# Four banks for gate and up, DMA transposes of three more activations, and a last token tile in two halves

**Trace summary.** How to read it: one execution, slowest core, us unless ns; L and a number is a source line. 1 busy time by engine, 2 the same in 40 slices (tenths; PEclk the granted TensorE clock), 3 DMA queues, 4 the chain that set the end, 5 groups by cost and what they waited for, 6 DMA issues and landing times.

```text
span 905.0 us, 10964 instructions
## 1 busy us (share of the span) xinstructions
PE 862.5 (95%) x3984; PEld 409.3 (45%) x3984; DVE 581.1 (64%) x854; ACT 489.5 (54%) x614; POOL 380.3 (42%) x219
## 2 busy tenths in 40 slices
PE   7999999879999989999999999979899999999996
PEld 4556444334444434444455544424344444444442
DVE  1477968989989978998847767767721411321155
ACT  4778788657886778578624445777620322023110
POOL 0554546656576756485660103757520221022000
PEclk9999999999999999999999999989999999999998
DMA  9950812314132132411500000322110111000111
GB/s 346 416 243 1 318 31 57 69 36 104 43 88 56 64 91 67 114 33 38 129 1 1 1 1 15 65 56 56 33 32 1 24 24 47 0 1 1 47 49 45
DMA packets 83717, 64.29 MB, mean 71 GB/s; under 512 B 75216, under 2 KB 75984, under 8 KB 80848
## 3 DMA queue, kind: packets, MB, share of 16 engines
q1 hardware_dynamic: 83088, 62.56, 23.5%
q10 hardware_dynamic: 576, 1.05, 0.4%
HBM read 41.31 MB, written 4.19 MB: 50 GB/s over the span
## 4 chain that ended last, share of the span: by engine, by line
PE 62%; DVE 17%; issue 5%; ACT 5%; DVEq 5%; POOL 4%; DMA 1%; SPq 1%; ACTq 0%; POOLq 0%
PE bank L1027 13%; PE bank L1020 13%; PE bank L1110 13%; DVE big L1310 6%; PE bank L1084 5%; PE bank L903 5%; DVEq L1311 4%; PE bank L936 3%; DVE sring L1298 3%; PE bank L915 3%; PE bank L978 3%; PE bank L955 3%; POOL attn L568 2%; PE bank L947 1%; ACT x_nat L661 1%
## 5 line engine op out<-in xcount | busy, mean ns | idle before, releaser
L1027 PE MATMUL bank<-x_reg,big 128*128 128x512 f16 x1040 | 248.0, 386 | 13.5 <-ACT sring L723 13.5
L1020 PE MATMUL bank<-x_reg,big 128*128 128x512 f16 x1040 | 242.6, 380 | 9.4 <-DVE sring L1298 9.4
L1027 PEld LDWEIGHTS bank<-x_reg,big 128*128 128x128 fp8e4 (+1 forms) x1040 | 102.2, 99 | 142.3 <-ACT sring L723 19.5
L1298 DVE SCALAR_TENSOR_TENSOR sring<-bank,u_sc,sring 128x512 f32<-128x512 f32 x108 | 80.2, 742 | 133.0 <-PE bank L1027 100.9
L1020 PEld LDWEIGHTS bank<-x_reg,big 128*128 128x128 fp8e4 (+1 forms) x1040 | 101.3, 98 | 136.6 <-DVE sring L1298 11.1
L541 POOL TENSOR_TENSOR attn<-sring,attn 128x512 f16<-128x512 f32 x64 | 114.1, 1783 | 113.0 <-ACT attn L733 109.2
L1084 PE MATMUL bank<-big,attn 128*128 128x512 fp8e4 x512 | 121.0, 379 | 3.5 <-DVE x_reg L1386 3.1
L723 ACT ACTIVATE sring<-bank,g_sc 128x512 f32<-128x512 f32 x108 | 73.1, 677 | 89.5 <-PE bank L1020 89.4
L604 POOL TENSOR_TENSOR attn<-sring,attn 128x512 f16<-128x512 f32 x24 | 34.9, 1453 | 144.6 <-ACT attn L751 144.6
L1310 DVE TENSOR_TENSOR big<-big,attn 128x1408 f32<-128x1408 f32 x42 | 89.3, 2126 | 0.8
L568 POOL TENSOR_SCALAR attn<-big 128x1408 uint8<-128x1408 f32 x36 | 72.8, 2021 | 22.1 <-ACT attn L710 12.5
(11 more groups left out here) (144 smaller groups left out, 1051.9 us busy)
## 6 DMA issues: line engine op xcount, KB each, us to landing
big<-w_in SPq DMA_DIRECT2D x24, 704.0 KB, 4.4
big<-gate_T_in SPq DMA_DIRECT2D x4, 1024.0 KB, 11.9
big<-up_T_in SPq DMA_DIRECT2D x4, 1024.0 KB, 21.6
x_nat<-x_nat_in SPq DMA_DIRECT2D x4, 1024.0 KB, 21.9
big<-down_T_in SPq DMA_DIRECT2D x4, 1024.0 KB, 19.5
x_reg<-x_T_in SPq DMA_DIRECT2D x3, 1024.0 KB, 19.8
out<-x_nat SPq DMA_DIRECT2D x3, 1024.0 KB, 3.9
x_reg<-x_T_in ACTq DMA_DIRECT2D x4, 256.0 KB, 6.0
```

Of the source, the lines that this page charges most:

```text
L1020: m = pe.matmul(gate_ps(n)[:, :], w, x, start=(i == 0), stop=(i == len(ops[0]) - 1))
L1027: m = pe.matmul(up_ps(n)[:, :], w, x, start=(i == 0), stop=(i == len(ops[1]) - 1))
L1298: STT(out=sring[:, n % 2, :], in0=up_ps(n)[:, :], scalar=sc, in1=sring[:, n % 2, :], op0=ALU.mult, op1=ALU.mult).then_inc(f.h, 1)
```

**Old kernel.**

| what | value |
|---|---|
| median of three runs | 906.67 us (906.58 to 908.61) |
| profiled execution | 906.81 us |
| its span | 905.0 us |
| TensorE (PE) busy | 862.5 us, 95% |
| VectorE (DVE) busy | 581.1 us, 64% |
| ScalarE (ACT) busy | 489.5 us, 54% |
| GpSimd (POOL) busy | 380.3 us, 42% |
| granted TensorE clock, mean | 0.99 of full |

**Computes.**

```python
x = layernorm(x + attn(x, L0_attn_Wqkv, ...))          # x: 4 batches x 512 tokens x 512
# layer 0: wq = sign(w) * (|w| > 0.7 * mean|w|), hidden size 2048
x = layernorm(x + (silu(x @ (gq*gs).T) * (x @ (uq*us).T)) @ (dq*ds).T)
x = layernorm(x + attn(x, L1_attn_Wqkv, ...))
# layer 1: w -> NF4[searchsorted(bounds, w/absmax)] * absmax, blocks of 64, hidden size 1376
x = layernorm(x + (silu(x @ dq1.T) * (x @ dq2.T)) @ dq3.T)
```

**Modification.** Gate and up sums rotate over four banks, so gate of tile n waits for the SiLU of tile n-2, and up for the product of tile n-2. The rows of maxima and scales move to banks of the down projection (`Y[3]`, `Y[0]`) at moments when these are empty. Batches 0, 7 and 8 of x go through staging slots and DMA transposes like the others. The last three stripes are spread over fifteen tiles (3 to 17) of layer 1's FFN, from thirteen (4 to 16); one normalization moves from tile 8 to tiles 18 to 21, and some small steps of layer 0's FFN move by a few tiles. The last token tile is summed in two halves of 256 columns, in two banks, with a shorter reciprocal root behind it, and stored in two parts.

```diff
-CUM1 = [NQ * STRIPES0 + min(NQ * STRIPES1, max(0, NQ * STRIPES1 * (n - 3) // 13)) for n in range(N1)]
+CUM1 = [NQ * STRIPES0 + min(NQ * STRIPES1, max(0, NQ * STRIPES1 * (n - 2) // 15)) for n in range(N1)]
...
-X_AT = [(0, 3, 1), (0, 9, 2), (0, 20, 3), (0, 27, 4), (0, 43, 5), (0, 58, 6), (1, 3, 9), (1, 8, 10), (1, 23, 11)]
+X_AT = [(2, 0, 0), (0, 3, 1), (0, 9, 2), (0, 20, 3), (0, 27, 4), (0, 43, 5), (0, 58, 6), (3, 0, 7), (3, TT, 8),
+        (1, 3, 9), (1, 8, 10), (1, 23, 11)]
 X_NUM = {i: k for k, (_, _, i) in enumerate(X_AT)}
 X_TILES = {(phase, n + t): (TT * k + t, i, t) for k, (phase, n, i) in enumerate(X_AT) for t in range(TT)}
 W_AT = {(0, n + 3) if (phase, s < NSTR) == (0, True) else (1, 2) if phase == 0 else (1, n + 2): s
         for s, (phase, n) in enumerate(DONE_AT)}
-ROWS_AT = 14
-MAXROW_AT = (20, 27)
+ROWS_AT = 3
+LAST_X_AT = 18
 MAX_AT = {3: 1, 5: 2, 7: 3, 8: 7, 10: 4, 11: 5, 13: 6}
-MAX3_AT = {38: 0, 42: 1, 46: 2, 50: 3}
-AM3_AT = (35, 39, 43, 47)
+MAX3_AT = {40: 0, 42: 1, 44: 2, 46: 3}
+AM3_AT = (38, 41, 43, 45)
...
-            reg, at = (x_reg, 2048) if e >= TT * X_NUM[11] else (w_reg, 1536)
-            at += 512 * (e % 2)
+            i = X_AT[e // TT][2]
+            if i == 0:
+                reg, at = big, 10240 + 512 * e
+            else:
+                reg, at = (big, 0) if i in (7, 8) else (x_reg, 2048) if i == 11 else (w_reg, 1536)
+                at += 512 * (e % 2)
             return view(reg, at, 256, F16), view(reg, at + 256, 256, F16)
...
-        t_ps = X[3]
-        XT = (3, 2, 0, 1)
         def gate_ps(n):
-            return X[(2 * n) % 3]
+            return X[(2 * n) % 4]
         def up_ps(n):
-            return X[(2 * n + 1) % 3]
+            return X[(2 * n + 1) % 4]
+        def last_ps(h):
+            return (Y[TT - 1], gate_ps(N1 - 1))[h][:, 0:256]
...
+            for t in range(TT):
+                transposes(2, t + 1)
+            sp.wait_ge(a_tern, 8)
+            for s in range(4):
+                if s == 2:
+                    wait_xt(sp, 0)
+                sp.dma_start(amx[s], io["w12n"][s]).then_inc(s_amx[s], 16)
...
+            for t in range(2 * TT):
+                transposes(3, t + 1)
...
+                    if i == 0:
+                        act.wait_ge(a_tern, 6)
...
-            x_hi(at[0], 0)
+            for t in range(TT):
+                upper(2, t)
             ternary(6)
...
-                        act.activation(xh[B - 1][:, kt, :], X[XT[kt]][:, :], ACT.Copy, scale=XSCALE).then_inc(fx_hi, 1)
-                if b == 2:
-                    x_hi(at[1], 0)
+                if b in (1, 2):
+                    for t in range(TT):
+                        upper(3, TT * (b - 1) + t)
...
+                if LAST_X_AT <= n < LAST_X_AT + TT:
+                    normalize(11, B - 1, (n - LAST_X_AT,))
...
-                if l == 1 and b < B - 1:
+                if l == 1:
...
-                    if b == B - 1:
-                        pe.wait_ge(a.xlo, XT.index(t) + 1)
-                    elif l == 1 and b == 2:
-                        pe.wait_ge(fx_lo, XT.index(t) + 1)
-                    elif t == 2:
+                    if t == 2:
...
-                if n == 0:
-                    pe.wait_ge(a.xlo, 4)
-                elif j == 0:
+                if j == 0:
                     wait_xt(pe, X_NUM[8 * l + b])
                 if n == 0:
                     if l == 0:
...
                     else:
                         pe.wait_ge(s_wt, 32 * NSTR)
-                if n == 0:
-                    pe.wait_ge(a.exp, 4 * (B - 1) + 1)
-                elif n == 1:
-                    pe.wait_ge(a.exp, 4 * (B - 1) + 3)
+                if n < 2:
+                    pe.wait_ge(a.exp, 4 * (B - 1) + 2 * n + 1)
                 else:
-                    pe.wait_ge(f.h, n - 1)
+                    pe.wait_ge(f.silu, n - 1)
                 for i, (w, x) in enumerate(ops[0]):
                     m = pe.matmul(gate_ps(n)[:, :], w, x, start=(i == 0), stop=(i == len(ops[0]) - 1))
                 m.then_inc(f.g_mm, 1)
-                if n == 0:
-                    pe.wait_ge(a.exp, 4 * (B - 1) + 2)
+                if n < 2:
+                    pe.wait_ge(a.exp, 4 * (B - 1) + 2 * n + 2)
                 else:
-                    pe.wait_ge(f.silu, n)
+                    pe.wait_ge(f.h, n - 1)
                 for i, (w, x) in enumerate(ops[1]):
                     m = pe.matmul(up_ps(n)[:, :], w, x, start=(i == 0), stop=(i == len(ops[1]) - 1))
                 m.then_inc(f.u_mm, 1)
...
-                    if l == 1 and b == 1:
-                        x_transposes(B - 1, 7, fx_mm, ((a.exp, 8), (a.v_sb, 3), (a.q_sb, 3), (a.k_sb, 3)))
-                    if b == 2:
-                        x_transposes(0, 8 * l, a.xt_mm, ((a.exp, 12), (a.v_sb, 4), (a.q_sb, 4), (a.k_sb, 4)))
...
-                pe.matmul(t_ps[:, 0:P], ones[:, :], mdiag[k + 1], start=True, stop=True).then_inc(t_max, 1)
+                pe.matmul(Y[3][:, 0:P], ones[:, :], mdiag[k + 1], start=True, stop=True).then_inc(t_max, 1)
             def scale_rows():
-                pe.wait_ge(at[1].exp, 4 * B)
                 pe.wait_ge(v_diag, 1)
+                pe.wait_ge(at[1].y_rd, 4 * (B - 1) + 1)
                 for t in range(2):
-                    m = pe.matmul(t_ps[:, t * P:(t + 1) * P], ones[:, :], diag3[:, t * P:(t + 1) * P], start=True, stop=True)
+                    m = pe.matmul(Y[0][:, t * P:(t + 1) * P], ones[:, :], diag3[:, t * P:(t + 1) * P], start=True, stop=True)
                 m.then_inc(r_mm, 1)
...
+                    if b < 3:
+                        max_row(b - 1)
                 pe.wait_ge(f.lo, n + 1)
                 for part, ring in enumerate((hring, lring)):
                     for t in range(TT):
+                        if j == 0 and b in (1, 2) and part == 0 and t == 3:
+                            pe.wait_ge(v_max, b)
...
+            def down1_halves():
+                f, b, t = ff[1], B - 1, TT - 1
+                pe.wait_ge(f.y_rd, 4 * (b - 1) + t + 1)
+                pe.wait_ge(f.silu, N1)
+                for h in range(2):
+                    for j in range(NT1):
+                        rows = P if j < NT1 - 1 else LASTROWS
+                        for part, (hp, wp) in enumerate(down1_ops(b, j)):
+                            m = pe.matmul(last_ps(h), hp[0:rows, t * P:(t + 1) * P], wp[0:rows, j, h * 256:h * 256 + 256],
                                           start=(j == 0 and part == 0), stop=(j == NT1 - 1 and part == 2))
                     m.then_inc(f.d_mm, 1)
...
-                    x_lo(at[0], 0)
+                    for t in range(TT):
+                        lower(2, t)
...
+                if n == NT0 + 2:
+                    max_read(0, fac[:, 9:10])
+                if n == 2 * NT0 + 2:
+                    max_read(1, fac[:, 5:6])
...
-                if n == 16:
+                if n == 14:
...
-                    x_lo(at[1], 0)
+                if b in (1, 2):
+                    for t in range(TT):
+                        lower(3, TT * (b - 1) + t)
...
+            def root(t):
+                var, y, z, _ = (nv[:, 1, k, t:t + 1] for k in range(4))
+                TS(var, mv[:, 1, t, 1:2], EPS, None, ALU.add)
+                dve.drain()
+                TS(y.bitcast(I32), var.bitcast(I32), -0.5, ROOT_BITS, ALU.mult, ALU.add)
+                dve.drain()
+                STT(out=z, in0=y, scalar=var, in1=y, op0=ALU.mult, op1=ALU.mult)
+                dve.drain()
+                STT(out=z, in0=z, scalar=-10.0 / 3.0 * ROOT_0 ** 2, in1=z, op0=ALU.add, op1=ALU.mult)
+                dve.drain()
+                STT(out=y, in0=z, scalar=5.0 * ROOT_0 ** 4, in1=y, op0=ALU.add, op1=ALU.mult)
+                dve.drain()
+                STT(out=z, in0=y, scalar=var, in1=y, op0=ALU.mult, op1=ALU.mult)
+                dve.drain()
+                STT(out=y, in0=z, scalar=-3.0 * ROOT_1 ** 2, in1=y, op0=ALU.add, op1=ALU.mult)
+                dve.drain()
+            def last_apply(t, h):
+                x = x_tile(B - 1, t) if h is None else x_tile(B - 1, t)[:, 256 * h:256 * h + 256]
+                TS(x, x, mv[:, 1, t, 0:1], nv[:, 1, 1, t:t + 1], ALU.subtract, ALU.mult).then_inc(ln_last, 1)
             def last_layernorm(t):
                 ln_stats(15, B - 1, (t,))
-                rsqrt(15, slice(t, t + 1))
-                dve.drain()
-                x = x_tile(B - 1, t)
-                TS(x, x, nv[:, 1, 1, t:t + 1], nv[:, 1, 3, t:t + 1], ALU.mult, ALU.add).then_inc(ln_last, 1)
+                root(t)
+                last_apply(t, None)
+            def last_half(h):
+                dve.wait_ge(ff[1].d_mm, 4 * B + h)
+                y, sc = ytmp[:, 256 * h:256 * h + 256], sc_bc[:, 256 * h:256 * h + 256]
+                TTo(y, last_ps(h), sc, ALU.mult).then_inc(ff[1].y_rd, 1)
+                dve.drain()
+                x = x_tile(B - 1, TT - 1)[:, 256 * h:256 * h + 256]
```

(118 more changed lines are left out.)

**Forecast.** TensorE was taken to bound most of the span, waiting between its stretches for ScalarE and VectorE. Transposes +8, banks with stripes -7 and tail -2 summed to about -1 us: 906 us, range 897 to 915.

**Outcome.**

| | before | after |
|---|---|---|
| median of four runs | 906.75 us (906.58 to 908.61) | 919.01 us (918.51 to 919.48) |
| profiled execution's span | 905.0 us | 917.7 us |
| TensorE busy | 862.5 us | 863.6 us |

What follows compares the result with a forecast made beforehand.

Steps and rivals of the forecast that it cites:

- The DMA transposes: Batches 0, 7 and 8 of x: DMA instead of TensorE transposes, 15 us of stalls against 5.2 removed, net plus 8.
- a stall of about 5 us: Per batch of x moved to DMA: TensorE waits while ScalarE's third copy, ahead of the projection's evacuation, awaits a staging slot.
- VectorE's slack: Early in layer 0's FFN, it may hide 2 us of the plus 10 from the transposes.
- 12.7 us for issues and landing: Per batch on SyncE: eight DMA transpose issues of 1.27 us each and a landing 2.5 us later.
- the slot wait: ScalarE's third copy waits for the first tile to land, two slots being granted; with it a batch takes about 15 us.
- The step that failed: the last stripe: Layer 1's FFN: the last stripe lands later, which may stall the down projection by 1 us.
- Four banks: Gate and up waits for SiLU (13.5 us) and product (9.4): 8 of 22.9 us won, spreading stripes included; net minus 7.
- The tail: End of the kernel, from 896.92 to 902.38 us: three 0.69 us operations halve, three small steps go; minus 2 us.

**Why the prediction was wrong.**

**The main cause, outright.** The forecast was 906 us, with a range of 897 to 915; the kernel took 919.01. Two parts of the change each cost about 1.1% of the time, and the rest of it won 1.0%. With TensorE's transposes put back alone the kernel took 909.87 us against 919.01, with the last stripes at their old pace alone 909.16, with both 898.38 (before: 906.75, and 907.81 in the series of these three).

**The DMA transposes: nearly right in size, and in part by luck.** The prediction estimated a stall of about 5 us for each of the three batches, because ScalarE's copies wait for one of two staging slots, and so 15 us against 5.2 us of TensorE work removed; it let VectorE's slack hide 2 of the net 10. Counted between fixed points of TensorE's program, the changed kernel lost 4.3 us ahead of layer 0's first down projection and 5.3 us in layer 1's attention, 9.6 in all, and with TensorE's transposes put back it took 9.1 us less. Nothing was hidden: from that down projection to its last two tiles layer 0's FFN took 339.98 us when started late and 339.93 when not.

The three waits that were forecast as 15 us are 8.3 us, for ScalarE, as the prediction said. Behind each, the projection's eight matmuls took about 2 us longer (5.40 us instead of 3.43 the first time, with a granted clock of 0.57 of full over 91 to 95 us). The prediction had no term for the clock, though the kernel before shows it: over 590 to 610 us, with its longest wait in them (4.35 us, up to 597.41), the granted clock was 0.83.

```profile
590.00:610.00 20.00, 15.35 (x57) 6.21 (x58) 12.26 (x11) 17.48 (x21) 10.73 (x6) 0.83 0.20 56
```

Yet the clock is worth only about 1.0 us of the 9.6. With the stripes at their old pace the clock did not fall behind the same three waits, and the next blocks of TensorE then waited for ScalarE instead (1.67, 1.04 and 1.04 us). The first of them, gate:

```profile
95.98 1.89 PE L1012 MATMUL bank<-x_reg,big 128*128 128x512 f16 x8 [1.67 <-ACT attn L658]
```

So ScalarE's lateness set the loss, which is the prediction's mechanism; that 8.3 us of waits and what followed them came to the size of a forecast built on 15 is luck. What it missed is a second limit close behind. With four slots ScalarE's 18.5 us of waiting were gone, and the kernel still took 917.75 us (ratio to before 1.0107, against 1.0130 with overlapping intervals). SyncE issues a batch's eight DMA transposes one behind the other in 10.5 us, with two slots or four; the last lands 2.5 us after its issue began, 11.7 us after the first. With four slots TensorE had about 9.1 us of work left under that (81.82 us to 90.96), and waited 2.6 us. The prediction's 12.7 us for issues and landing counted the 2.5 us from the end of the last issue, and its 15 us with the slot wait are not seen on SyncE: the slot wait delays ScalarE, not the last landing.

The Trainium skill, "VectorE: DVE Perf Modes", section "Rules for kernel authors", says to transpose 128x128 on TensorE where a PSUM destination is fine and by DMA otherwise. This case agrees for transposes on the critical path: 16 on TensorE took 1.75 us per batch, the eight DMA transposes 11.7 us from the first issue to the last landing. The Trainium skill, "DMA: Bandwidth & Descriptors", section "Silent corruption: two transposing streams in flight at once", warns that transposes issued from two engines and in flight at the same time can corrupt each other; issuing from two engines would be a way around SyncE's limit, and no run here tried it.

**The step that failed: the last stripe.** The prediction counted 1 us for a last stripe that lands later. It cost 10.6 us: with the stripes' pace as the only difference, TensorE's stretch up to the first down projection of layer 1 was 7.8 us longer and that down projection 2.8 us. In the kernel before, the last of the stripe's transposes is issued at 663.1 us, such a transpose lands 3.6 us after its issue began, so at about 666.7 us, and the down projection that reads it starts at 668.73 without a wait (the issue line with its landing, and TensorE's timeline):

```profile
L458 SPq DMA_TRANSPOSE big<-x_reg x8: 1375/1516/1669, 562.8 to 663.1; - x8
...
DMA to landing us min/median/max: 3.5/3.6/3.8
```

```profile
668.73 28.67 PE L1110 MATMUL bank<-big,attn 128*128 128x512 f16 x132
```

The slack was about 2.0 us. Counted from the gate of layer 1's third tile, the change made the stripe land 6.2 us later (5.2 us of it are the tile by which it was moved), and TensorE, with fewer waits for banks, reached the down projection 2.2 us earlier. After, the chain of waits runs along the last stripe (start us, us, what):

```profile
666.89 2.52 POOL big L581
...
670.71 0.80 ACT x_nat L676
671.51 0.58 ACT sring L740
...
672.18 0.75 DVE sring L1296
672.94 1.54 DVE x_reg L1283
...
674.50 1.37 SPq L453
...
675.91 3.50 DMA big<-x_reg
...
679.66 20.48 PE bank L1100 x81
```

GpSimd finishes the last stripe at 669.4 us. Between ScalarE's half of it and VectorE's (672.94) stand, in program order, a normalization that the change moved there (0.80 us), a SiLU and the product. Then come the issue and the landing. TensorE waits 6.7 us, and the clock is granted at 0.61 of full over 675 to 688 us. With the old pace 1.2 us of this wait are left, and the down projection runs at full clock.

The wider spread starts a tile earlier, too. A GpSimd instruction of 2.54 us begins at 552.93 us and a small VectorE step beside it takes 2.43 us instead of 0.16, in a chain to the diagonal that the moved row of scales reads. TensorE waits 2.5 us there, and 0.2 us with the old pace. So the 10.6 us are 5.5 us of the wait for the stripe, 2.3 of the wait for the row of scales and 2.8 of the clock in the down projection. Moving the row forward cost next to nothing without the wider spread.

**Four banks: nearly right.** The prediction counted 8 us won from 22.9 us of gate and up waits. From its first down projection to its last two tiles, layer 0's FFN got 3.1 us shorter in all kernels that have the banks, and with the stripes at their old pace layer 1's stretch up to its first down projection took 119.89 us instead of 123.22. That is 6.4 us together. The banks, the moved rows and the smaller moves were not tried apart, so how the 6.4 us divide among them stays open. Gate and up wait 10.6 us less, but waits for GpSimd's low half in front of layer 0's down projection grew from 0.3 to 6.7 us, in six of at most 1.3 us: with a bank to spare TensorE gets ahead until the next thing that it must wait for.

**The tail: half.** Minus 2 us was counted, 1.1 to 1.3 us measured. The 256-column operations took 0.42 us and not half of 0.69; from these two an estimate of 0.15 us of each (2 x 0.42 - 0.69) does not shrink with the columns.

In sum: +9.6 for the transposes, +10.6 for the stripes, -6.4 for the banks and what goes with them and -1.1 for the tail make the profile's +12.7. The forecast sum had +8, -7 (with the stripe's +1 in it) and -2. The failed term is the stripe, 10 times what was allowed; without it the kernel took 909.16 us, inside the stated range.

**What to carry to other kernels.**

Before work is spread later or moved onto a DMA queue, look up in the trace how long before its reader it lands now, and count what else will bring the reader forward: here about 2 us were left, the trace of the kernel before shows it, and the change used up 8.4 (6.2 of the stripe, 2.2 of TensorE). Count a queue's issue times one behind the other, the landing from the start of the last issue, and ask which compute lies between producer and consumer. Of the nine batches prepared many tiles ahead by DMA, no transpose held up TensorE; three prepared just in time cost about 9 us. Before a wait is taken away, look for the limit behind it: two staging slots more took 18.5 us of waiting off ScalarE, and the kernel took 917.75 us instead of 919.01.

**What was not expected of the hardware.**

A stall of TensorE may cost more than the wait. Behind the wait of 6.7 us the down projection took 31.33 us instead of 28.50. The same wait of 3.8 us ahead of a projection was followed by a granted clock of 0.57 in the changed kernel's profile and 1.00 in that of the kernel with the old stripes, where the eight matmuls took 3.70 us (3.60 where nothing waits):

```profile
90.61 3.70 PE L987 MATMUL bank<-w_reg,attn 128*128 128x512 f32 x8 [3.79 <-ACT attn L670]
```

And there the time was not all won: the gate behind it then waited 1.67 us for ScalarE, so layer 0's first down projection started at the same time to 0.02 us. A VectorE step on 128x4 elements took 2.43 us instead of 0.16, and ended with a GpSimd instruction that had begun just before it (timelines of the kernel after, VectorE and then GpSimd):

```profile
553.06 2.43 DVE L1203 SCALAR_TENSOR_TENSOR nv<-nv 128x4 f32<-128x4 f32 x1
```

```profile
552.93 2.54 POOL L572 TENSOR_TENSOR big<-big,rc 128x1408 f32<-128x1408 f32 x1
```

The Trainium skill, "SBUF — State Buffer", section "Who interferes with whom", says that a VectorE instruction with two SBUF inputs and a GpSimd instruction that reads SBUF can't work at once: whichever starts first blocks the other to its end. This trace agrees: 2.43 us for a step of 0.16.
